# Attention's loads of the next pair's values and constants placed behind the rows of maxima in the same queue, and GpSimd's value copies two slots and one slot later

## The chip, the core and the metric

The kernel runs on one core of a Trainium2 chip. A core has five engines with their own instruction streams (TensorE for matmuls, VectorE, ScalarE, GpSimd and the sync engine SP, which here only issues DMAs) and 16 DMA engines that serve all queues. The metric is the device time of one execution in microseconds. The kernel before takes 3269.28 us, the median of three runs (3265.33 to 3270.79).

## The reference

One layer of a small vision transformer on 64 images: patches are embedded, attention with relative positions is added, then a mixture of experts with a shared network is added. Only the attention matters here:

```python
def _L0_attn_ref(x, Wq, Wk, Wv, u, v, Wo, bo):
    ...
    scores = (term1 + term3 + _rel_shift(term2 + term4)) / jnp.sqrt(jnp.asarray(dk, dtype=x.dtype))
    attn = jax.nn.softmax(scores, axis=-1)
    out = jnp.einsum('bhqk,bhkd->bqhd', attn, V).reshape(B, S, H * dv)
    return out @ Wo + bo
```

There are 64 images of S = 196 tokens, 16 heads of 16 columns each, and 256 model columns. The shifted term brings one key position whose score is a constant of the row ("constants" `c` below), and an image's last rows read the next token's values, which is why values are loaded twice, once shifted by one token.

## The kernel before, in words

The program has three stages: `project` (patches, normalisation, the projections; it writes the stacked queries and keys, the values `v`, the constants `c` and the residual `h0` to HBM), `attend` (the attention, the only stage that the change touches) and the two feed-forward networks. `attend` is fully written out in order by Python loops; no scheduler moves anything.

A **pair** is two images that share their loads; there are 32 pairs. A **slot** is four heads of one image, so an image has four slots and a pair eight, r % 8 = 0 to 7. A slot has two **positions**, c = 0 and 1, one for each half (98 rows) of the image's tokens. Every engine walks the same positions in the same order and does its own share in each; in the code `s` is the slot, `k` the image, `n` the pair, `q` the slot within the image, `g` the image within the pair, and `u` the pair's buffer (two buffers of everything). In one position TensorE does, in this order:

- `stage_v` (L1008, L1012): the probabilities of the slot before times the values `v32`. It waits for GpSimd's masks.
- `stage_s` (L961 to L970): raw scores of the slot six ahead (LAG = 6), from which VectorE takes the row maxima (L892).
- `stage_e` (L985 to L998): the scores again, now with the negated row maximum added by two more rows of the stacks `L` and `U`, so that ScalarE can take the exponential directly (L833, L836). The first of these matmuls, L985, writes `psF`.
- in some positions a transpose or the output projection of the image before.

The two rows in `L` and `U` are the **rows of maxima**, `mrow`. For the next image they come about at q = 2, c = 1 of the present one: VectorE has the 16 heads' maxima one slot earlier, joins them with the constants (L899 to L909), TensorE transposes them (L1032), VectorE copies them to `mrow` (L914), and SP copies them by four small DMAs into `L` and `U` (L723). `stage_e` waits for them at the first position of the next image, one slot and a half later:

```python
if q == 0 and c == 0:
    pe.wait_ge(m_in.sems[g], m_in.at(k, g))
```

So the rows go out at r % 8 = 2 (for the pair's second image, used at r % 8 = 4) and at r % 8 = 6 (for the next pair's first image, used at r % 8 = 0).

SP issues every load and store in one queue, in the order of its own positions, and a wait in it holds back all that follows. For pair n+1 or n+2 it loads the stacks of eight heads in eight DMAs (`load_stacks`, L661 and L667), the constants, the values and the shifted values (`load_tokens`, L683), and `h0` (L687); it stores finished images (L707) and fills a part of the experts' input with zeros (L716, 1152 KB each pair). GpSimd masks the probabilities (L777, L781), and copies the next pair's values from `vraw` into the padded form `v32` in two halves (`values`, L765), each of which waits for the three loads of `load_tokens`. VectorE waits for the same three loads where it joins the next pair's constants, at r % 8 = 5, c = 1.

Of the kernel before, what the change touches and what calls it, by code (L numbers as in the profile page):

```python
# [27 lines left out]
PAIRS = T // PAIR  # L28
# [9 lines left out]
def kind_offset(n, m, kind):  # L38

    return ((n * 2 + m) * KINDS + kind) * KIND_SIZE  # L40
# [53 lines left out]
def known(x, low, high):  # L94

    return not isinstance(x, int) or low <= x < high
# [11 lines left out]
def tiles_of(ap, rows=TILE):  # L108

    return ap.rearrange("(t p) c -> p t c", p=rows)  # L110
# [423 lines left out]
def attend(nc, d):  # L534
# [8 lines left out]
    with stage(nc) as ctx:  # L543
# [6 lines left out]
        def signal(name, per=1):  # L550
            return Signal(nc, ctx, "p2_" + name, per)
# [51 lines left out]
        pv_ok, ot_ok = signal("pv", 2), signal("ot")  # L603
# [17 lines left out]
        def where(i, r):  # L621

            return i * BODY + r, i * 4 + r // 4, i * 2 + r // 8, r % 4, r // 4 % 2, r // 8 % 2

        def positions(eng, position):
            for r in range(-LAG, 0):
                for c in range(2):
                    position(0, r, c)
            for i in range(IMAGES // 4):
                for r in range(BODY):  # L630
                    for c in range(2):
                        position(i, r, c)
            for r in range(4):
                for c in range(2):
                    position(IMAGES // 4, r, c)
# [4 lines left out]
        with nc.Block() as block:  # L640
            @block.sync
            def _(sp):
                for s in (*stacks, tokens_in, h0_in, m_in, h1_out, rinsed):
                    s.open(sp)
                for dst, name in ((ident, "ident"), (never32, "never")):
                    sp.dma_start(dst[:], d[name]).then_inc(masks_in, 16)

                def one_kind(n, m, kind):
                    return bass.AP(d["stack"].tensor, kind_offset(n, m, kind), [[8 * PAIR, DK], [1, 8 * PAIR]])

                def two_kinds(n, m, shift, kind, step):
                    return bass.AP(d["stack"].tensor, kind_offset(n, m, kind) + shift,
                                   [[8 * PAIR, DK], [step, 2], [1, 8 * PAIR]])

                def load_stacks(n, u, m):
                    sp.sem_inc(passed["sp"], 1)

                    half = slice(8 * m, 8 * m + 8)

                    def pairs(dst, r, kind, step, shift=0):  # L660
                        sp.dma_start(dst[u][32 * r:32 * r + 32, half, :],  # L661
                                     two_kinds(n, m, shift, kind, step)).then_inc(stacks[m].sems[u], 16)

                    pairs(L, 0, QH, (QL - QH) * KIND_SIZE)
                    pairs(L, 2, QH, (AH - QH) * KIND_SIZE)
                    pairs(K, 0, KH, 0)
                    sp.dma_start(K[u][64:STACK:2, half, :], one_kind(n, m, KL)).then_inc(stacks[m].sems[u], 16)  # L667
                    pairs(U, 0, QH, (QL - QH) * KIND_SIZE)
                    pairs(U, 2, QH, (BH - QH) * KIND_SIZE + 1)
                    pairs(L, 1, AH, (AL - AH) * KIND_SIZE)  # L670
                    pairs(U, 1, BH, (BL - BH) * KIND_SIZE, 1)

                def load_key_rows(u):
                    table = d["keyrows"]
                    sp.dma_start(K[u][32:64], bass.AP(table.tensor, table.offset,
                                                      [[HEADS * PAIR, DK], [0, 2], [1, HEADS * PAIR]])).then_inc(keys_in[u], 16)
                    sp.dma_start(K[u][65:STACK:2], table[DK:2 * DK]).then_inc(keys_in[u], 16)
                    sp.dma_start(K[u][STACK:ROWS], table[3 * DK:3 * DK + 2]).then_inc(keys_in[u], 16)

                def load_tokens(n, u):  # L680
                    sp.sem_inc(passed["sp"], 1)
                    for dst, name, shift in ((cnext, "c", 0), (vraw, "v", 0), (vnext, "v", 1)):
                        sp.dma_start(dst[u][:], tiles_of(d[name][bass.ds(n * PAIR + shift, PAIR), :])).then_inc(tokens_in.sems[u], 16)  # L683

                def load_h0(n, u):
                    sp.sem_inc(passed["sp"], 1)
                    sp.dma_start(h0[u][:], tiles_of(d["h0"][bass.ds(n * PAIR, PAIR), :])).then_inc(h0_in.sems[u], 16)  # L687

                load_stacks(0, 0, 0)
                sp.wait_ge(corners, 2)  # L690
                load_key_rows(0)
                load_stacks(0, 0, 1)
                load_tokens(0, 0)
                for dst, name in ((wo, "wo"), (bo, "bo")):
                    sp.dma_start(dst[:], d[name]).then_inc(setup, 16)
                load_h0(0, 0)
                load_stacks(1, 1, 0)
                sp.wait_ge(corners, 8)
                load_key_rows(1)
                load_stacks(1, 1, 1)  # L700
                load_tokens(1, 1)
                load_h0(1, 1)

                def store_h1(k, g):
                    sp.wait_ge(h1_ok.sem, h1_ok.at(k))
                    sp.sem_inc(passed["sp"], 1)
                    sp.dma_start(tiles_of(d["h1"][bass.ds(k * S, S), :]), h1[g][:]).then_inc(h1_out.sems[g], 16)  # L707

                sp.wait_ge(zeroed, 1)
                each = ROWS_ALL // PAIRS // 128  # L710

                def position(i, r, c):
                    s, k, n, q, g, u = where(i, r)
                    if c == 0 and r % 8 == 3 and known(n, 0, PAIRS):

                        sp.dma_start(d["xe"][bass.ds(n * (each * 128), each * 128), :].rearrange("(p r) c -> p r c", r=each),  # L716
                                     zero[:].unsqueeze(1).broadcast_to([128, each, C])).then_inc(rinsed.sems[u], 16)
                    if c == 1 and q == 2 and known(k, -1, IMAGES - 1):
                        g1, u1 = (g + 1) % 2, (r + 4) // 8 % 2
                        sp.wait_ge(mrow_ok.sem, mrow_ok.at(k + 1))  # L720
                        for dst in (L, U):
                            for part in range(2):
                                sp.dma_start(dst[u1][STACK + part:STACK + part + 1, :, g1 * S:g1 * S + S],  # L723
                                                     mrow[g1][HEADS * part:HEADS * (part + 1), :]).then_inc(m_in.sems[g1], 16)
                    if c == 1 and q == 0 and known(k, 2, IMAGES + 1):
                        store_h1(k - 2, g)
                    if c == 0 and r % 8 == 0 and known(n, 1, PAIRS - 1):
                        sp.wait_ge(e_ok.sem, e_ok.at(s - 1))
                        load_stacks(n + 1, 1 - u, 1)
                        sp.wait_ge(ev_ok.sem, ev_ok.at(k - 1))  # L730
                        sp.sem_inc(passed["sp"], 1)
                        sp.wait_ge(v32_ok.sem, v32_ok.at(n - 1))
                        load_tokens(n + 1, 1 - u)
                    if c == 0 and r % 8 == 4 and known(n, 1, PAIRS - 1):
                        sp.wait_ge(h1_ok.sem, h1_ok.at(k - 2))
                        load_h0(n + 1, 1 - u)
                    if c == 1 and r % 8 == 6 and known(n, 0, PAIRS - 2):
                        sp.wait_ge(e_ok.sem, e_ok.at(s - 1))
                        load_stacks(n + 2, u, 0)

                positions(sp, position)
                store_h1(IMAGES - 1, 1)
                sp.wait_ge(h1_out.sems[0], h1_out.at(IMAGES - 2, 0))
                sp.wait_ge(h1_out.sems[1], h1_out.at(IMAGES - 1, 1))
                for u in range(2):
                    sp.wait_ge(rinsed.sems[u], rinsed.at(PAIRS - 2 + u, u))

            @block.gpsimd
            def _(pool):
# [34 lines left out]
                def position(i, r, c):  # L784
                    s, k, n, q, g, u = where(i, r)
                    if known(s, 0, SLOTS):
                        clear_masked(s, c)
                    if c == 0 and r % 8 == 3 and known(n, 0, PAIRS - 1):
                        pool.wait_ge(pv_ok.sem, pv_ok.at(s - 4))
                        values(n + 1, 1 - u, 0)  # L790
                    if c == 0 and r % 8 == 5 and known(n, 0, PAIRS - 1):
                        values(n + 1, 1 - u, 1)
                    if c == 0 and r % 8 == 7 and known(n, 0, PAIRS - 1):
                        bias(n + 1, 1 - u, 0)
# [1491 lines left out]
```

## Time and profile before

| | |
|---|---|
| median of three runs | 3269.28 us |
| the profiled execution's own time | 3275.91 us |
| its span in the trace | 3274.2 us |
| TensorE (PE) busy over the span | 2944.4 us (90%) |
| PE's weight loads (PEld) | 2213.8 us (68%) |
| VectorE (DVE) | 2240.8 us (68%) |
| ScalarE (ACT) | 1647.5 us (50%) |
| GpSimd (POOL) | 1875.7 us (57%) |
| DMA queue q1 (all that SP issues) | 430.82 MB, 50.2% of the 16 engines |
| queue q8 (instructions) | 321 packets, 5.26 MB |

The profile comes from one execution, whose span is the time from its first to its last instruction. In the trace, attention lies from about 614 to 1884 us. A row of the view of waits says which engine, at which line, stood idle until which other event, for how long in total, how often, and the longest. In the timeline a row gives the start, the duration, the engine, the line, the operation with output and inputs, how many such instructions were merged, and in square brackets the idle time before it and what ended that. "issue" there means that the profile shows nothing that the engine waited for. PEclk is the TensorE clock that was granted, 1.00 being the full 2.4 GHz and 0.50 being 1.2 GHz.

### The profile page before, as it was taken

The page shows a single profiled execution, that of the slowest core. Times are in us where ns is not written, and L with a number is a line of the kernel's source. Part 1 is how long each engine was busy: PE and PEld are TensorE (multiplying, and loading weights), DVE is VectorE, ACT ScalarE, POOL GpSimd, SP SyncE. Part 2 cuts the span into 40 slices and gives each one's busy share as a digit, 9 for nine tenths or more (in the row PEclk, how much of TensorE's full clock was granted, in tenths as well). Part 3 has the DMA queues.
Part 4 walks back from the last instruction along what each step waited for, and adds up shares of the span by engine and source line. Part 5 has one row for each costly group of instructions (what it writes and reads, how often), then busy time and mean ns, then how long its engine had stood idle before and what let it go on. Part 6 is the DMA issues. An engine that isn't in the chain of part 4 may idle for free. (4 is left out here: it accounts for less than half of the span.)

```text
span 3274.2 us, 106570 instructions
## 1 busy us (share of the span) xinstructions
PE 2944.4 (90%) x43750; PEld 2213.8 (68%) x43835; DVE 2240.8 (68%) x5627; ACT 1647.5 (50%) x3331; POOL 1875.7 (57%) x2093
## 2 busy tenths in 40 slices
PE   7999998399999999999999947799999899999998
PEld 6887777277777777777777712466666666666665
DVE  5888787567777777777777647776333377777775
ACT  5677776156656655656666634444444322222221
POOL 2545455256666666666666634546677156666666
PEclk9999999589999999999999969899999999999999
DMA  5776766636666555556665346333675443778432
GB/s 163 225 217 207 218 206 186 167 109 164 156 160 157 152 147 147 148 156 166 166 165 156 95 138 201 98 78 82 166 176 170 98 82 71 110 112 112 74 57 37
DMA packets 594705, 466.07 MB, mean 142 GB/s; under 512 B 289385, under 2 KB 571549, under 8 KB 593780
## 3 DMA queue, kind: packets, MB, share of 16 engines
q1 hardware_dynamic: 549528, 430.82, 50.2%
q0 software_dynamic: 44736, 29.00, 5.3%
q8 instruction: 321, 5.26, 0.7%
q14 instruction: 120, 0.98, 0.1%
HBM read 230.00 MB, written 212.77 MB: 135 GB/s over the span
## 5 line engine op out<-in xcount | busy, mean ns | idle before, releaser
L2035 POOL DMA_INDIRECT out<-ex_y,ex_rows x248 | 413.2, 1666 | 298.6 <-DVE ex_y L2138 242.2
L892 DVE TENSOR_REDUCE p_mx<-p_psS 98x2 f32<-98x390 f32 (+1 forms) x1024 | 527.6, 557 | 0.0
L833 ACT ACTIVATE p_after<-p_psF 98x392 f32<-98x392 f32 x512 | 254.8, 498 | 475.6 <-PE p_psF L985 465.0
L836 ACT ACTIVATE p_probs<-p_psE 98x392 f32<-98x392 f32 x1024 | 450.1, 496 | 0.8 <-PE p_psE L995 0.8
L777 POOL TENSOR_SCALAR_AFFINE_SELECT p_after<-p_after 98x392 f32<-98x392 f32 x512 | 275.0, 537 | 288.6 <-ACT p_after L833 288.0
L886 DVE COPY_PREDICATED p_psS<-p_later,p_psS 98x62 f32<-98x62 uint32 x1024 | 217.8, 226 | 275.0 <-PE p_psS L967 178.7
L961 PE MATMUL p_psS<-p_K,p_L 96*32 96x96 bf16 (+7 forms) x8192 | 315.8, 226 | 54.6 <-DVE p_later L873 31.6
L781 POOL TENSOR_SCALAR_AFFINE_SELECT p_probs<-p_probs 98x392 f32<-98x392 f32 x512 | 275.0, 537 | 86.7 <-ACT p_probs L836 85.5
L970 PE MATMUL p_psS<-p_K,p_U 96*32 96x194 bf16 (+6 forms) x7168 | 310.0, 219 | 8.8 <-issue 8.8
L1008 PE MATMUL p_psO<-p_probs,p_v 98*32 98x196 f32 x4096 | 292.0, 353 | 2.8 <-issue 2.5
L961 PEld LDWEIGHTS p_psS<-p_K,p_L 96*32 96x32 bf16 (+1 forms) x8192 | 245.3, 96 | 66.0 <-DVE p_later L873 31.7
L1552 ACT ACTIVATE sh_g<-sh_psG,sh_first_b 128x512 f32<-128x512 f32 (+1 forms) x200 | 135.8, 679 | 283.7 <-PE sh_psG L104 273.0
L985 PE MATMUL p_psF<-p_U,p_K 98*98 98x98 bf16 x2048 | 202.8, 223 | 48.9 <-DMA p_U<-p_mrow 47.4
L1528 POOL DMA_INDIRECT scratch_xe<-sh_xs,sh_sidx x196 | 202.8, 1035 | 74.1 <-issue 53.9
L970 PEld LDWEIGHTS p_psS<-p_K,p_U 96*32 96x32 bf16 (+1 forms) x7168 | 235.4, 98 | 12.1 <-issue 11.8
L104 PE MATMUL sh_psG<-sh_xT,sh_first_w1h 128*128 128x512 bf16 (+1 forms) x776 | 230.3, 377 | 12.6 <-DMA sh_blk<-in_blk 11.1
L104 PE MATMUL sh_psY<-sh_first_w2h,sh_gh 128*128 128x256 bf16 x784 | 214.5, 274 | 0.1
L104 PE MATMUL sh_psY<-sh_first_w2h,sh_gl 128*128 128x256 bf16 x784 | 214.4, 274 | 0.0
L104 PE MATMUL sh_psY<-sh_first_w2l,sh_gh 128*128 128x256 bf16 x784 | 214.4, 273 | 0.0
L2072 ACT ACTIVATE ex_g<-ex_psG,ex_first_b 128x512 f32<-128x512 f32 (+1 forms) x128 | 85.7, 669 | 250.0 <-PE ex_psG L104 250.0
L440 POOL TENSOR_TENSOR p_st<-p_k,p_st 128x784 bf16<-128x784 f32 x32 | 53.6, 1677 | 274.6 <-ACT p_st L327 274.6
L985 PEld LDWEIGHTS p_psF<-p_U,p_K 98*98 98x98 bf16 x2048 | 137.7, 128 | 104.4 <-DMA p_U<-p_mrow 52.3
(291 smaller groups left out, 8943.0 us busy)
## 6 DMA issues: line engine op xcount, KB each, us to landing
scratch_stack<-p_st SPq DMA_DIRECT2D x64, 784.0 KB, 6.5
p_L<-scratch_stack SPq DMA_DIRECT2D x192, 196.0 KB, 4.5
p_U<-scratch_stack SPq DMA_DIRECT2D x192, 196.0 KB, 4.4
scratch_xe<-p_zero SPq DMA_DIRECT2D x32, 1152.0 KB, 6.5
p_x<-in_x SPq DMA_DIRECT2D x16, 1344.0 KB, 11.0
p_x<-in_x SPq DMA_DIRECT2D x16, 1008.0 KB, 9.0
p_K<-scratch_stack SPq DMA_DIRECT2D x64, 196.0 KB, 4.4
p_vraw<-scratch_v SPq DMA_DIRECT2D x32, 392.0 KB
```

Of the source, the lines that this page charges most:

```text
L104: last = nc.tensor.matmul(out, a, b, start=start and k == 0, stop=stop and k == len(todo) - 1)
L777: nc.gpsimd.affine_select(after[c][:], after[c][:], pattern=[[0, 4], [-1, TILE]], compare_op=ALU.is_ge, fill=nothing, base=-2, channel_mul ...
L781: nc.gpsimd.affine_select(diagonal, diagonal, pattern=[[0, 4], [1, TILE]], compare_op=ALU.is_ge, fill=nothing, base=0, channel_multiplier= ...
L833: act.activation(after[c][:].rearrange("p h t -> p (h t)"), psF[:, 0:4 * TILE], ACT.Exp, scale=DK ** -0.5).then_inc(p_ok.sem, 1)
L836: act.activation(probs[c][:, b, :], psE[:, b, 0:PAIR], ACT.Exp, scale=DK ** -0.5).then_inc(p_ok.sem, 1)
L886: nc.vector.copy_predicated(own[:, :, OWN + 1:OWN + QUARTER], later[c][:].unsqueeze(1).broadcast_to([TILE, 2, QUARTER - 1]), own[:, :, 0:Q ...
L892: nc.vector.tensor_reduce(mx[g1][:, c, 4 * q1 + 2 * b:4 * q1 + 2 * b + 2], own, AX.X, ALU.max).then_inc(s_max.sem, 1)
L961: last = nc.tensor.matmul(bank[at:at + tall, end - count:end], low[:, cut], key[:, first:first + count], start=True, stop=True)
L970: last = nc.tensor.matmul(bank[at:at + tall, left:left + OWN - row], up[:, cut], key[:, first + row + 2:first + S], start=True, stop=True)
L985: last = nc.tensor.matmul(psF[:, j * TILE:(j + 1) * TILE], K[u][0:ROWS, h][:, mid], U[u][0:ROWS, h][:, mid], start=True, stop=True)
L1008: nc.tensor.matmul(psO[32 * j:32 * j + 32, 0:S], v32[u][:, 2 * g + c, 4 * q + j, :], probs[c][:, j // 2, (j % 2) * S:(j % 2 + 1) * S], sta ...
L2035: nc.gpsimd.indirect_dma_start(out=d["out"], out_offset=bass.IndirectOffsetOnAxis(ap=rows[w][0:height, at:at + 1], axis=0), in_=y[u][0:hei ...
```

## The change

```diff
@@ SP, in position(i, r, c)
                     if c == 0 and r % 8 == 0 and known(n, 1, PAIRS - 1):
                         sp.wait_ge(e_ok.sem, e_ok.at(s - 1))
                         load_stacks(n + 1, 1 - u, 1)
+                    if c == 1 and r % 8 == 2 and known(n, 1, PAIRS - 1):
                         sp.wait_ge(ev_ok.sem, ev_ok.at(k - 1))
                         sp.sem_inc(passed["sp"], 1)
                         sp.wait_ge(v32_ok.sem, v32_ok.at(n - 1))
                         load_tokens(n + 1, 1 - u)
@@ GpSimd, in position(i, r, c)
-                    if c == 0 and r % 8 == 3 and known(n, 0, PAIRS - 1):
-                        pool.wait_ge(pv_ok.sem, pv_ok.at(s - 4))
+                    if c == 0 and r % 8 == 5 and known(n, 0, PAIRS - 1):
+                        pool.wait_ge(pv_ok.sem, pv_ok.at(s - 6))
                         values(n + 1, 1 - u, 0)
-                    if c == 0 and r % 8 == 5 and known(n, 0, PAIRS - 1):
+                    if c == 0 and r % 8 == 6 and known(n, 0, PAIRS - 1):
                         values(n + 1, 1 - u, 1)
```

The three loads of `load_tokens` for the next pair, with their two waits, move in SP's queue from r % 8 = 0, c = 0 to r % 8 = 2, c = 1. In that position the branch for the rows of maxima stands further up in the code, so the rows are issued first and the loads follow them. GpSimd's first copy of the values moves from r % 8 = 3 to 5 and waits for the same event as before (the last use of the buffer); the second moves from 5 to 6. No instruction is added or removed; lines below L729 carry a number one higher in the changed kernel.

SP's queue in the second half of a pair's loads, before: eight stack loads, then the tokens (`p_cnext`, `p_vraw`, `p_vnext`), the store of an image, the rows of maxima, the zeros, `h0`.

```order
L661 DMA p_L<-scratch_stack 32x1x3136
L661 DMA p_U<-scratch_stack 32x1x3136
L683 DMA p_cnext<-scratch_c 98x4x16 [waits p2_ev,p2_v32]
L683 DMA p_vraw<-scratch_v 98x4x256
L683 DMA p_vnext<-scratch_v 98x4x256
L707 DMA scratch_h<-p_h 98x2x256 [waits p2_h1]
L723 DMA p_L<-p_mrow 1x16x196 [waits p2_mrow]
L723 DMA p_L<-p_mrow 1x16x196
L723 DMA p_U<-p_mrow 1x16x196 x2
L716 DMA scratch_xe<-p_zero 1152x1x256
L687 DMA p_h<-scratch_h 98x4x256 [waits p2_h1]
```

The same place now:

```order
L661 DMA p_L<-scratch_stack 32x1x3136
L661 DMA p_U<-scratch_stack 32x1x3136
L707 DMA scratch_h<-p_h 98x2x256 [waits p2_h1]
L723 DMA p_L<-p_mrow 1x16x196 [waits p2_mrow]
L723 DMA p_L<-p_mrow 1x16x196
L723 DMA p_U<-p_mrow 1x16x196 x2
L683 DMA p_cnext<-scratch_c 98x4x16 [waits p2_ev,p2_v32]
L683 DMA p_vraw<-scratch_v 98x4x256
L683 DMA p_vnext<-scratch_v 98x4x256
L716 DMA scratch_xe<-p_zero 1152x1x256
L687 DMA p_h<-scratch_h 98x4x256 [waits p2_h1]
```

The three token loads went from ahead of the store and of the four DMAs with the rows of maxima to behind them, directly ahead of the zeros.

GpSimd's queue from slot r % 8 = 3 to 5, before (`p_v<-p_vraw` are the value copies, `p_after` and `p_probs` the masks of one position):

```order
L781 AFFINE_SELECT p_probs<-p_probs 98x4x98 [waits p2_probs]
L765 COPY p_v<-p_vraw 98x32x16 [waits p2_pv,p2_tokens_in_0]
L777 AFFINE_SELECT p_after<-p_after 98x392 [waits p2_probs]
L781 AFFINE_SELECT p_probs<-p_probs 98x4x98 [waits p2_probs]
L777 AFFINE_SELECT p_after<-p_after 98x392 [waits p2_probs]
L781 AFFINE_SELECT p_probs<-p_probs 98x4x98 [waits p2_probs]
L777 AFFINE_SELECT p_after<-p_after 98x392 [waits p2_probs]
L781 AFFINE_SELECT p_probs<-p_probs 98x4x98 [waits p2_probs]
L809 TENSOR_TENSOR p_attn<-p_num,p_rden 98x256 [waits p2_attnT_in_psum,p2_num]
L777 AFFINE_SELECT p_after<-p_after 98x392 [waits p2_probs]
L781 AFFINE_SELECT p_probs<-p_probs 98x4x98 [waits p2_probs]
L765 COPY p_v<-p_vraw 98x32x16 [waits p2_tokens_in_0]
```

GpSimd's queue from slot 5 to 6 now:

```order
L810 TENSOR_TENSOR p_attn<-p_num,p_rden 98x256 [waits p2_attnT_in_psum,p2_num]
L778 AFFINE_SELECT p_after<-p_after 98x392 [waits p2_probs]
L782 AFFINE_SELECT p_probs<-p_probs 98x4x98 [waits p2_probs]
L766 COPY p_v<-p_vraw 98x32x16 [waits p2_pv,p2_tokens_in_0]
L778 AFFINE_SELECT p_after<-p_after 98x392 [waits p2_probs]
L782 AFFINE_SELECT p_probs<-p_probs 98x4x98 [waits p2_probs]
L778 AFFINE_SELECT p_after<-p_after 98x392 [waits p2_probs]
L782 AFFINE_SELECT p_probs<-p_probs 98x4x98 [waits p2_probs]
L766 COPY p_v<-p_vraw 98x32x16 [waits p2_tokens_in_0]
L810 TENSOR_TENSOR p_attn<-p_num,p_rden 98x256 [waits p2_attnT_in_psum,p2_num]
```

The first copy, which is the first on GpSimd to wait for the loads, now stands where the second one stood.

## Rows read from the trace of the kernel before

**Rows 1.** Windows view, attention's steady part: busy of each engine, PEclk, DMA share.

```profile
core 0: us, PE busy (x) PEld busy (x) DVE busy (x) ACT busy (x) POOL busy (x), PEclk, DMA share, GB/s
690.00:1860.00 1170.00, 1089.74 (x29337) 872.05 (x29335) 867.98 (x2774) 712.90 (x1872) 749.35 (x1267) 0.96 0.59 154
```

**Rows 2.** Waits in 690 to 1860 us: total us, times, longest us.

```profile
PE p_psF L985 <- DMA p_U<-p_mrow: 38.1, 23, 2.6
...
PE p_psS L970 <- issue: 8.8, 7, 2.9
PE p_psO L1012 <- issue: 8.2, 8, 2.0
...
PE p_psS L961 <- DMA p_U<-scratch_stack: 7.2, 16, 1.2
PE p_psS L961 <- issue: 6.1, 5, 2.3
...
PE p_psO L1008 <- issue: 2.5, 4, 1.1
```

**Rows 3.** Timeline of SP's queue around a pair's second image: start, duration.

```profile
1205.50 0.59 SPq L661 DMA_DIRECT2D p_U<-scratch_stack  x1
1206.28 0.42 SPq L683 DMA_DIRECT2D p_cnext<-scratch_c  x1
1206.74 1.60 SPq L683 DMA_DIRECT2D p_vraw<-scratch_v  x1
1208.39 0.46 SPq L683 DMA_DIRECT2D p_vnext<-scratch_v  x1
1208.96 0.39 SPq L707 DMA_DIRECT2D scratch_h<-p_h  x1
1209.39 1.18 SPq L723 DMA_DIRECT2D p_L<-p_mrow  x2
1210.61 1.22 SPq L723 DMA_DIRECT2D p_U<-p_mrow  x2
1211.87 0.60 SPq L716 DMA_DIRECT2D scratch_xe<-p_zero  x1
```

**Rows 4.** Timeline, the first image's rows (1190 us) and the second's (1208 us).

```profile
1190.54 0.24 DVE L914 COPY p_mrow<-p_psM 32x196 bf16<-32x196 bf16 x1
...
1192.59 1.22 SPq L723 DMA_DIRECT2D p_U<-p_mrow  x2
...
1195.60 0.38 PE L985 MATMUL p_psF<-p_U,p_K 98*98 98x98 bf16 x4
...
1208.27 0.24 DVE L914 COPY p_mrow<-p_psM 32x196 bf16<-32x196 bf16 x1
...
1215.77 0.57 PE L985 MATMUL p_psF<-p_U,p_K 98*98 98x98 bf16 x4 [2.32 <-DMA p_U<-p_mrow]
```

**Rows 5.** Timeline of PE, five of its waits on "issue".

```profile
709.53 0.22 PE L961 MATMUL p_psS<-p_K,p_L 96*32 96x64 bf16 x3 [2.30 <-issue]
...
1634.88 0.36 PE L1008 MATMUL p_psO<-p_probs,p_v 98*32 98x196 f32 x2 [0.77 <-issue]
...
1640.49 0.37 PE L1012 MATMUL p_psO<-p_after,p_v 98*32 98x98 f32 x7 [0.51 <-issue]
...
1646.37 0.24 PE L1012 MATMUL p_psO<-p_after,p_v 98*32 98x98 f32 x1 [1.64 <-issue]
...
1760.52 0.28 PE L1012 MATMUL p_psO<-p_after,p_v 98*32 98x98 f32 x2 [2.02 <-issue]
```

**Rows 6.** Windows view between three of these waits (columns as in rows 1).

```profile
1634.88:1640.48 5.60, 5.10 (x127) 4.00 (x127) 3.18 (x9) 2.99 (x8) 3.47 (x6) 1.00 1.01 287
1640.49:1646.36 5.87, 4.24 (x126) 3.37 (x126) 3.38 (x11) 2.77 (x7) 3.27 (x7) 1.00 0.61 182
```

**Rows 7.** Windows view behind the wait of 1215.77 us.

```profile
1215.80:1222.60 6.80, 6.80 (x120) 5.43 (x120) 2.23 (x8) 2.88 (x7) 2.77 (x5) 0.51 0.50 140
```

**Rows 8.** Timeline of GpSimd, the first copy of the values.

```profile
1213.57 0.61 POOL L765 COPY p_v<-p_vraw 98x512 f32<-98x512 f32 x1 [2.16 <-issue]
```

## The prediction

> **What bounds the kernel now.** I read the table of engines first, then the waits of attention alone, then the timeline around the largest wait on TensorE, and last the windows view for the clock. TensorE bounds attention: in the steady stretch from 690 to 1860 us, 30 pairs of images, it is busy 1089.74 of 1170 us while no other engine passes 872 [rows 1], and each other engine's waits there end with TensorE. So a change is worth what it gives back on TensorE. Three things cost TensorE time there. It waits 38.1 us, 23 times, for the rows of maxima; 25.6 us, 24 times in four groups (8.8, 8.2, 6.1, 2.5), on "issue"; and 7.2 us for stacks [rows 2]. And its clock is below full: 0.96 in the mean, so 0.04 x 1170 = 47 us of work are lost to it [rows 1].
>
> The wait for the maxima falls almost only on a pair's second image: 22 of the 23, one pair each, with one exception of 0.65 us. The two timelines show why [rows 3, 4]. For the first image the maxima are copied at 1190.54, the last DMA with them is issued by 1193.81, and TensorE uses them at 1195.60, without waiting, 4.82 us after the copy ends (1190.78). For the second image the copy ends at 1208.51, but SP is still busy with the token loads and a store, issues the rows only from 1209.39 to 1211.83, and they then stand behind 808 KB of values in the rings. TensorE, which arrives at 1215.77 - 2.32 = 1213.45, gets them at 1215.77. Here both the late issue and the bytes ahead are in the way.
>
> Behind the wait the clock falls: in the 6.80 us after 1215.77 it is 0.51, the 1.2 GHz level, although TensorE is busy throughout [rows 7]. Before that stretch the engine had stood still for 2.32 us. Such a stretch costs 3.4 us of work, more than the wait.
>
> **The change, part by part.** *The rows of maxima.* In the sample pair SP ends the stack loads at 1206.09 and the store takes 0.39, so by 1207 it stands at the maxima's wait, and can issue them at 1208.54, 0.85 us earlier than now [rows 3]. With nothing large in front they should land as for the first image, whose 4.82 us after the copy make 1208.51 + 4.82 = 1213.33. TensorE arrives at 1213.45. So the wait goes, with a margin of 0.1 us in the sample that is a lower bound, since the first image did not wait at all. What may remain is the tail of the stack loads, whose last was issued 3 us ahead of the rows. Bounds: 0 (as the first image) to 0.5 us in each of 22 pairs = 11 us; I take 2 us, near the first image's row. Of 38.1 us some 37.4 belong to second images, so this part gives **-35 us**.
>
> *The token loads* now follow the rows, at about 1211.0 instead of 1206.3, and the zeros (1152 KB), `h0` (392 KB) and a store follow at once. Nobody is late for them if they land as before: the last was issued by 1208.85 and GpSimd, waiting, went on at 1213.57, 4.7 us later [rows 3, 8]. That makes 1213.6 + 4.7 = 1218.3. GpSimd's copy now stands two slots after the one at which it arrived at 1213.57 - 2.16 = 1211.41; four slots take 1213.45 - 1195.60 = 17.85 us [rows 4], two take 8.9, so it arrives at 1220.3, 2 us late enough. VectorE's need for the constants comes half a slot later still. The 2.16 us for which GpSimd waits today go too. They were hidden behind TensorE's wait and would not be without it (its masks of slot 3 are used in slot 4), so moving the copies earns nothing by itself but keeps the first gain whole. If the cover is gone (landing over 2 us later), each further us is one us of GpSimd, of which half a slot is again hidden: 0 here, bound +1 us a pair = +30.
>
> *What the maxima's wait has hidden* is the main doubt. The timeline shows three "issue" waits, at 1634.88, 1640.49 and 1646.37, in a pair that has no wait for maxima [rows 5], and between them stand 127 + 127 and 126 + 126 matmuls and weight loads [rows 6]: 254 and 252, the same count within two. Waits that come after equal counts of instructions, whatever the instruction, are waits for the next block of the program itself; one crossing took 5.60 and the next 5.87 us, with the DMA engines at 1.01 and 0.61 of their time. These waits sit in the stretch in which the tokens, zeros and stores move. They are shared out very unevenly: 17 of them, 22.6 us (the first at 709.53, the last at 1760.52), lie in the eight pairs that have no wait for maxima, 2.8 us a pair; the other 22 pairs have 3.0 us together, 0.14 a pair. While TensorE waits for maxima, its next block arrives. Take the wait away, and blocks are waited for in all pairs. Below, the cost is nil (no pair changes); above, all 30 pairs have 2.8 us, 84 us instead of 25.6, **+58 us**. In the new order a pair has one unbroken burst of transfers of about 8.5 us behind the maxima where it had one from 1206 on and another from 1212 on, and of these three waits one or two crossings at most fall into it. So I take half of 2.8, 1.4 us a pair, 42 us, **+16 us**.
>
> Here the Trainium skill speaks for a different result. Its page "Runtime: NRT & Kernel Launch", section "Instruction fetch mechanics", says that instructions are refilled in 16 KiB blocks of 256 while the current block runs, and that this is hidden because issue is slower than the refill. The block size agrees with the counts between the waits [rows 6]; that it is hidden does not, since 0.77, 0.51 and 1.64 us of standing still are on record [rows 5]. By that rule nothing would be uncovered, and the sum would be without its third term.
>
> *The clock.* Lost work follows the standing still that comes in one piece. Now 38.1 + 25.6 + 7.2 = 71 us of waits go with 47 us of lost work. Afterwards 3 + 42 + 7 = 52 us: 47 x 52/71 = 34, a gain of **-13 us**. Bounds: all of it stays, 0, or nearly all goes, -40.
>
> *SP's queue.* The eight loads ahead keep their places, so the stack wait of 7.2 us stays. The rows of the next pair's first image are 20 us further on and nothing of this change is in front of them. GpSimd's second copy, 0.61 us, now stands at slot 6 ahead of the masks, with no wait: nothing.
>
> **Sum**: -35 + 16 - 13 = -32 us, all within attention. The profiled execution took 3275.91 us with a span of 3274.2; it would be 3244. The same difference from the median of 3269.28 gives **3237 us**, 1.0% faster. What a measurement of this kernel tells from no change is about 0.2%, 6.5 us.
>
> **Rivals.**
>
> *The full gain.* Block waits are a consequence of the tokens being in front, not hidden by the wait. For it: in the pair at 1634 us the first two waits fall in the stretch in which the tokens were in flight, and that stretch is now free of them for 4 us. Then they shrink from 25.6 to some 10, the wait goes, and little sets off the clock: 35 + 15 + 35 = 85 us, 3184. The rule of "Instruction fetch mechanics" leads the same way, to 35 + 13 and more. Against it: the same bytes pass, only later.
>
> *An even swap.* TensorE stands as long for its program as it stood for the maxima. With w us of block waits a pair, the balance of waits is -35 + (30w - 25.6), and the clock follows them; it is nil at w = 2.0. For it: the pairs without a wait for maxima show 2.8. Time: 3263 to 3276.
>
> *Slower.* The place is the same crossing of a 256-instruction block, in the burst behind the maxima at slots 3 to 5 of each pair: tokens, zeros, `h0` and a store now run without the gap, and two crossings in a row meet it. All pairs then look like the eight: waits -35 + 58 = +23, and lost clock 47 x (3 + 84 + 7)/71 = 62, +15: +38 us, 3307. It decides from w above 2.0 us. Against it: the eight pairs have their 2.8 us in three crossings, the first of which comes before the point at which the burst can now begin.
>
> *No effect*, because the rows would land no earlier behind the tail of the stacks: the price is up to the whole 35 us not gained, 3269. Against it: the last stack load is issued 3 us before the rows, and stack loads are behind TensorE's needs only by 7.2 us in 16 cases.
>
> **Numbers.** The forecast (3215 to 3257) has 0.5; the full gain (below 3215) 0.2; the swap and no effect together 0.17, of which half would show as faster or slower by a little; slower (above 3276) 0.13. The range that holds 8 in 10 runs from 3182 to 3274; the likeliest case alone spans 3215 to 3257. Faster by over 0.2% is the first two and a part of the third: 0.76; within 0.2%: 0.1; slower: 0.14.
>
> **What would show it.** In the waits, "PE p_psF <- DMA p_U<-p_mrow" should fall from 38.1 us to under 5, and SP's timeline should show the rows right behind VectorE's copy in every pair. GpSimd's copies should show no wait. The "issue" waits on PE should rise from 25.6 to about 42 us and be found in nearly every pair, one each. PEclk over the steady part should be 0.97. If the issue waits stay at 25 or less, the full gain is right; if they pass 64, the swap or the slower case. A wait of VectorE at L900 or of GpSimd at L766, or waits for maxima at the first images, would mean that the tokens are late, which I have priced at nothing.

## The result, and the profile after

The changed kernel takes 3259.59 us (median of 20 runs, 3246.61 to 3273.28), against 3271.92 us for the kernel before in 20 runs beside it (3260.43 to 3290.04). The ratio is 0.996, 95% interval 0.9943 to 0.9977: 12 us faster, clear of noise, but less than half of the 32 us that were forecast, and above the forecast's range of 3215 to 3257.

In the profile after (one execution of 3272.7 us, span 3271.0) the steady stretch of attention reads as follows (the windows view, columns as in [rows 1]):

```profile
690.00:1860.00 1170.00, 1105.17 (x29412) 879.50 (x29401) 874.82 (x2779) 719.34 (x1889) 752.83 (x1279) 0.95 0.56 154
```

and TensorE's waits in it (total us, times, longest us), which answer to [rows 2]:

```profile
PE p_psS L962 <- issue: 13.7, 12, 2.1
PE p_psS L971 <- issue: 10.9, 10, 3.0
PE p_psO L1013 <- issue: 5.9, 6, 2.0
PE p_psF L986 <- issue: 5.9, 4, 2.4
PE p_psE L999 <- issue: 5.2, 3, 2.1
PE p_psS L968 <- issue: 4.7, 2, 3.0
...
PE p_psS L962 <- DMA p_U<-scratch_stack: 3.2, 7, 0.8
...
PE p_psE L996 <- issue: 2.1, 1, 2.1
...
PE p_psF L986 <- DMA p_U<-p_mrow: 1.6, 6, 0.4
...
PE p_psO L1009 <- issue: 1.5, 3, 0.6
```

The wait for the maxima went from 38.1 us to 1.6. With one more of 1.1 us at L1050 the "issue" waits are 51.0 us, where the kernel before has 28.9 over all its lines (the 25.6 of [rows 2] are its four largest groups). The clock is 0.95, where it was 0.96.

One pair shows what was gained and what was given back. The timeline of the changed kernel around the second image's rows, DVE, SP and PE put together (start, duration, what):

```profile
1234.26 0.24 DVE L915 COPY p_mrow<-p_psM 32x196 bf16<-32x196 bf16 x1
...
1234.52 1.17 SPq L723 DMA_DIRECT2D p_L<-p_mrow  x2
1235.73 1.23 SPq L723 DMA_DIRECT2D p_U<-p_mrow  x2
1237.15 0.42 SPq L683 DMA_DIRECT2D p_cnext<-scratch_c  x1
1237.61 0.45 SPq L683 DMA_DIRECT2D p_vraw<-scratch_v  x1
1238.11 1.96 SPq L683 DMA_DIRECT2D p_vnext<-scratch_v  x1
...
1239.32 0.38 PE L986 MATMUL p_psF<-p_U,p_K 98*98 98x98 bf16 x4
...
1240.11 0.61 SPq L716 DMA_DIRECT2D scratch_xe<-p_zero  x1
...
1248.22 0.29 PE L986 MATMUL p_psF<-p_U,p_K 98*98 98x98 bf16 x3 [2.39 <-issue]
```

SP issues the rows 0.02 us after VectorE's copy ends (1234.50), and TensorE uses them 4.82 us after the copy, with no wait. In each of the 31 pairs from 690 to 1860 us SP issues the second image's rows within 0.1 us of the copy; in the kernel before it was more than 0.3 us late in 10 of 30. But 9 us later, within the burst of tokens, zeros, `h0` and a store, TensorE stands still for 2.39 us in the middle of four equal matmuls. And behind it the clock falls, as it fell behind the wait for the maxima [rows 7]:

```profile
1245.70:1248.20 2.50, 0.13 (x1) 0.05 (x2) 2.14 (x9) 0.00 (x0) 0.60 (x2) 1.00 0.93 297
...
1249.80:1253.20 3.40, 3.40 (x61) 2.81 (x60) 1.82 (x5) 0.77 (x3) 0.66 (x2) 0.55 0.00 0
```

The first window is the standing still, with the DMA engines at 0.93 of their time and 297 GB/s; in the second, 1.6 us further on, the DMA engines are idle, TensorE is busy throughout, and its clock is at 0.55, mostly the 1.2 GHz level.

That the "issue" waits are for the program itself can be read from their places. Between two of them in the changed kernel lie 253 + 253 matmuls and weight loads, two blocks, as one block in [rows 6] has 254 and 252:

```profile
1731.76:1742.86 11.10, 9.09 (x253) 7.27 (x253) 6.58 (x20) 5.93 (x17) 6.42 (x11) 1.00 0.60 176
```

If all of TensorE's records (matmuls, weight loads and its sequencer's own) are numbered by their start and the number is divided by 256, every "issue" wait of the steady part leaves the same remainder, 17, or 18 where the late matmul stands right behind its equally late weight load: all 28 of the kernel before's, and all 42 and 52 in two profiles of the changed kernel.

The records of the instruction queue (q8) say the same. The steady part has one 16 KB packet for each such place, within one (231 packets for 231 places in the kernel before, 233 for 232 in the changed one), and each of the 28 and 42 waits ends 1.2 to 1.6 us after such a packet has ended. In the changed kernel a block's packet starts, as a median, 0.8 us after the place before it was passed when nothing else of SP's moved in between, and 2.6 us after it, at most 7.0, when packets of 1024 B did, as those of tokens and zeros are; the packet itself takes 1.1 us. So what comes late is the start of the next block's packet.

### The profile page after: what moved, and what is told of

Its sections match the earlier page's. It is cut to its first block and busy times, and to the rows that moved or that the text cites. A ratio compares the mean times of both kernels' runs of the same rounds, so it can differ in the third digit from the quotient of the medians.

```text
span 3271.0 us, 106570 instructions
## 1 busy us (share of the span) xinstructions
PE 2955.7 (90%) x43750; PEld 2215.5 (68%) x43835; DVE 2246.2 (69%) x5627; ACT 1648.1 (50%) x3331; POOL 1872.4 (57%) x2093
## 5 line engine op out<-in xcount | busy, mean ns | idle before, releaser
L962 PE MATMUL p_psS<-p_K,p_L 96*32 96x64 bf16 (+7 forms) x8192 | 317.8, 225 | 58.2 <-DVE p_later L874 31.3
L971 PE MATMUL p_psS<-p_K,p_U 96*32 96x162 bf16 (+6 forms) x7168 | 312.0, 219 | 11.0 <-issue 10.9
L2073 ACT ACTIVATE ex_g<-ex_psG,ex_b 128x512 f32<-128x512 f32 (+1 forms) x128 | 85.6, 669 | 229.8 <-PE ex_psG L104 229.8
```

The lines of the kernel that those rows point to most:

```text
L962: last = nc.tensor.matmul(bank[at:at + tall, end - count:end], low[:, cut], key[:, first:first + count], start=True, stop=True)
L971: last = nc.tensor.matmul(bank[at:at + tall, left:left + OWN - row], up[:, cut], key[:, first + row + 2:first + S], start=True, stop=True)
```

## The experiments

My theory after the result: the rows of maxima are on time now; the gain is given back as waits for 256-instruction blocks of TensorE's program, which come late while a burst of SP's transfers is queued; and since each is one piece of standing still, the clock falls about as often as before (17 times in the changed kernel's steady part, 18 in the kernel before's). The rivals: GpSimd's part does the work and SP's nothing (or the reverse); TensorE is held by something else, such as the bytes per pair, and whatever wait is taken away comes back as another; the clock term was chance.

### Each half of the change alone

SP's half alone (`sp_only`), the kernel before with this edit:

```diff
                         load_stacks(n + 1, 1 - u, 1)
+                    if c == 1 and r % 8 == 2 and known(n, 1, PAIRS - 1):
                         sp.wait_ge(ev_ok.sem, ev_ok.at(k - 1))
```

> Only SP's part: the token loads behind the rows of maxima, GpSimd's copies where they were (slots 3 and 5). Theory (the values must be copied later because they now land later): GpSimd reaches its first copy about 3 us after the copy of the maxima and the tokens land about 9 to 10 us after it, so GpSimd stands still for some 6 to 7 us a pair instead of 2.4, its masks of slot 3 come late and TensorE waits for them, 2 to 5 us a pair: 3330 to 3420 us. The wait for maxima is gone all the same (under 5 us). Rival (the wait is hidden, GpSimd has room): within 10 us of the changed kernel, about 3260.

Measured: 3407.56 us, ratio 1.0396 (1.0337 to 1.0454). Its largest waits:

```profile
POOL p_v L766 <- issue: 192.0, 27, 8.8
...
PE p_psO L1009 <- POOL p_probs L782: 155.8, 27, 7.6
...
PE p_psF L986 <- DMA p_U<-p_mrow: 2.3, 7, 0.6
...
PE p_psS L971 <- issue: 2.0, 5, 0.6
```

GpSimd stands still 7.1 us a pair for the tokens, and TensorE 5.8 us a pair for GpSimd's masks, a little more than the 2 to 5 expected. The theory holds otherwise: the time lies in its range, and against the changed kernel it costs 148 us to move the loads without the copies. The copies are a condition of the change and not an extra. The "issue" waits are only 5.3 us over all lines here, though the burst is the same: while TensorE stands still for the masks, its next block arrives.

GpSimd's half alone (`pool_only`), the changed kernel with this edit:

```diff
                         load_stacks(n + 1, 1 - u, 1)
-                    if c == 1 and r % 8 == 2 and known(n, 1, PAIRS - 1):
                         sp.wait_ge(ev_ok.sem, ev_ok.at(k - 1))
```

> Only GpSimd's part: copies at slots 5 and 6, tokens loaded where they were. Theory (GpSimd's 72.6 us of waits lay beside TensorE's wait for the maxima): they vanish and the time stays, 0 to -5 us, wait for maxima still 35 to 40 us. Rival (GpSimd's late masks cost time in the kernel before): -8 us or more, which would be most of the 13 us that the whole change gained.

Measured: 3266.12 us against 3270.62, ratio 0.9979 (0.9951 to 1.0007): not told apart from the kernel before. GpSimd's waits for the tokens are gone (the kernel before has the first line below, this one none like it), TensorE's for the maxima are not (second and third line):

```profile
POOL p_v L765 <- issue: 72.6, 30, 3.6
```

```profile
PE p_psF L985 <- DMA p_U<-p_mrow: 38.2, 27, 2.9
PE p_psS L970 <- issue: 10.6, 10, 2.3
```

So nearly all of the 72.6 us of GpSimd's waits were hidden: without them the time is 4 us less, with an interval from 16 us less to 2 us more. By time alone this doesn't exclude the rival of 8 us or more, nor tell this half from the whole change (0.996); what tells them apart are the waits for the maxima, 38.2 us here and 1.6 there.

### The zeros moved into the idle stretch

Both in the changed kernel (`after_zeros_late`) and in the kernel before (`before_zeros_late`):

```diff
-                    if c == 0 and r % 8 == 3 and known(n, 0, PAIRS):
+                    if c == 1 and r % 8 == 5 and known(n, 0, PAIRS):
+                        sp.wait_ge(e_ok.sem, e_ok.at(s))
...
```

> The changed kernel, with the DMA of zeros (1152 KB a pair) moved from slot 3 to slot 5, second position, where SP first waits until TensorE has made that position's scores, so that it runs in the stretch in which the DMA engines are idle. Theory (the gain was given back as waits for 256-instruction blocks, which come late when tokens, zeros, h0 and a store run as one burst): TensorE's issue waits in 690 to 1860 us fall from 51 to 15 to 25 us, the clock rises from 0.95 to 0.97 or 0.98, and the time is 3215 to 3230 us. Rival (TensorE is held back by something else, block waits only show it): issue waits stay near 50 us and the time at 3255 to 3265.

Measured: 3228.54 us against 3270.62, ratio 0.9861 (0.9818 to 0.9903), some 31 us below the changed kernel. The clock is 0.97; the issue waits fell to 36.5 us over all lines, of which the largest are

```profile
PE p_psS L962 <- issue: 14.2, 14, 2.0
PE p_psS L971 <- issue: 7.3, 11, 1.9
```

The direction and the time (3215 to 3230) are the theory's. The waits fell by less than it said (15 to 25): tokens, `h0` and a store still run as one burst, and 23.5 us of the waits end 8 to 18 us behind the copy of the second image's maxima, where the changed kernel has 44.6.

> The kernel before, with the zeros moved in the same way. Theory (same): the wait for maxima stays at 35 to 40 us, since the tokens in front of them stay; the issue waits fall from 29 to about 15 us, the time by 10 to 20 us to 3252 to 3262. Rival (the zeros matter to the maxima too): the wait for maxima falls as well, and the time by 30 us or more.

Measured: 3253.39 us, ratio 0.9927 (0.9903 to 0.9952), 17 us less than the kernel before, as expected. But not by the expected way. The wait for maxima fell too, and the issue waits (31 us over all lines, 28.9 before) did not:

```profile
PE p_psF L985 <- DMA p_U<-p_mrow: 24.8, 22, 2.4
PE p_psS L970 <- issue: 12.4, 8, 3.0
```

The zeros are issued behind the rows, and still TensorE waits 13 us less for the rows without them. I had not expected that. By the landings in the trace the second image's rows land 6.4 us after VectorE's copy on the mean, against 6.8 and 6.7 in two profiles of the kernel before, and SP is late at them in 3 of 31 pairs instead of 10 and 6 of 30. Whether the zeros are the cause is left open: `front_spread` below also has them away from the rows, and there the rows land after 6.7 us and the wait is 32.5 us.

### The same kernels once more

> The changed kernel once more, for a second profile of the same program. The first had 1.6 us of waits for maxima, 51 us of issue waits and a clock of 0.95 in 690 to 1860 us. Theory (one block wait of about 1.7 us in one piece per pair keeps letting the clock fall): issue waits 45 to 60 us, clock 0.94 to 0.96. Rival (the clock of the first profile was chance, and the clock does recover as the prediction had it): clock 0.97 or more with issue waits of 40 to 50 us.

> The kernel before once more. Theory: waits for maxima 35 to 40 us, issue waits 25 to 35 us, clock 0.95 to 0.96, so that the clock lost in before and after is the same within what two profiles scatter. Rival: the clock differs between two profiles of one kernel by 0.02 or more, so that nothing can be said on it from one.

Measured, one execution each: the changed kernel 3262.18 us, the kernel before 3286.83. The steady stretches, the changed kernel's first:

```profile
690.00:1860.00 1170.00, 1094.65 (x29477) 873.17 (x29474) 873.93 (x2786) 719.75 (x1893) 754.79 (x1283) 0.97 0.56 155
```

and the kernel before's:

```profile
690.00:1860.00 1170.00, 1092.28 (x29034) 870.08 (x29034) 860.68 (x2750) 705.44 (x1853) 741.79 (x1256) 0.95 0.58 153
```

The waits repeat well: 36.7 us for the maxima in the kernel before (38.1 the first time) and 2.6 in the changed one (1.6), 32.2 us of issue waits before (28.9) and 58.5 after (51.0). The clock does not: 0.96 and 0.95 before, 0.95 and 0.97 after. The trace's clock records give more digits: 47.8 and 59.7 us of work lost before, 52.9 and 37.5 after. Neither side of `before_again` is met in full: its two profiles differ by 0.010, not by the rival's 0.02. And the changed kernel's 0.97 is above what the theory of `after_again` allowed. But the rival's conclusion stands: a scatter of 12 to 15 us between two profiles can't tell a difference of 13 us.

A larger sample is the clock over whole executions: 0.9535 on the average of the changed kernel's 20 runs, 0.951 to 0.952 in the 54 runs of the kernel before that stand beside the later experiments. That is 0.002 of 3270 us, an estimated 7 us of work that the change gave back; it is only an estimate, as the runs were not made side by side.

### The burst broken up

`after_spread` is the changed kernel with the same transfers at other times, SP waiting for TensorE's scores in between:

```diff
-                    if c == 0 and r % 8 == 3 and known(n, 0, PAIRS):
-                        sp.dma_start(d["xe"][bass.ds(n * (each * 128), each * 128), :].rearrange("(p r) c -> p r c", r=each),
-                                     zero[:].unsqueeze(1).broadcast_to([128, each, C])).then_inc(rinsed.sems[u], 16)
...
+                    for j, (slot, half) in enumerate(((4, 1), (5, 0), (5, 1))):
+                        if r % 8 == slot and c == half and known(n, 0, PAIRS):
+                            sp.wait_ge(e_ok.sem, e_ok.at(s, 3 * c + 3))
+                            sp.dma_start(d["xe"][bass.ds(n * (each * 128), each * 128), :].rearrange(
+                                "(p r) c -> p r c", r=each)[:, j * (each // 3):(j + 1) * (each // 3), :],
+                                zero[:].unsqueeze(1).broadcast_to([128, each // 3, C])).then_inc(rinsed.sems[u], 16)
+                    if c == 0 and r % 8 == 6 and known(n, 1, PAIRS - 1):
+                        sp.wait_ge(e_ok.sem, e_ok.at(s, 3))
+                        sp.wait_ge(h1_ok.sem, h1_ok.at(k - 2))
+                        load_h0(n + 1, 1 - u)
...
-                        load_tokens(n + 1, 1 - u)
+                        load_tokens(n + 1, 1 - u, (0, 1))
-                    if c == 0 and r % 8 == 4 and known(n, 1, PAIRS - 1):
-                        sp.wait_ge(h1_ok.sem, h1_ok.at(k - 2))
-                        load_h0(n + 1, 1 - u)
+                    if c == 0 and r % 8 == 4 and known(n, 1, PAIRS - 1):
+                        sp.wait_ge(e_ok.sem, e_ok.at(s, 3))
+                        load_tokens(n + 1, 1 - u, (2,))
```

> The changed kernel with the burst behind the maxima broken up: constants and values behind the maxima, the shifted values when slot 4's first scores are made, the store, then the zeros in three parts of 384 KB, each after the next half slot's scores, and h0 one half slot later. Same bytes and descriptors. Theory (block waits come from what is queued at once in front of the block): issue waits fall from 51 to under 20 us, the clock to 0.98 or more, time 3170 to 3200 us. Rival (block waits follow the bytes of a pair, or the 256-instruction supply is itself the bound): issue waits 35 us or more, as with the zeros alone moved (36.5), time 3220 or more.

Measured: 3176.77 us against 3276.01, ratio 0.9698 (0.9668 to 0.9728): 99 us faster than the kernel before, and 83 below the changed one. Its steady stretch (attention ends about 90 us earlier, so it is taken to 1780), and its largest waits on TensorE:

```profile
690.00:1780.00 1090.00, 1064.92 (x29579) 852.93 (x29581) 868.43 (x2790) 723.70 (x1908) 758.69 (x1290) 1.00 0.60 166
```

```profile
PE p_psS L970 <- DMA p_U<-scratch_stack: 4.5, 11, 0.7
PE p_psS L970 <- issue: 4.3, 9, 0.8
PE p_psS L979 <- issue: 3.3, 7, 0.8
PE p_psF L994 <- issue: 1.0, 1, 1.0
...
PE p_psF L994 <- DMA p_U<-p_mrow: 0.6, 2, 0.4
```

The same bytes, in 35.5 us a pair instead of 38.4, so it is not bytes that bound it. The issue waits are 11 us in all, none longer than 1.0 us, and the clock is 1.00: it never fell in this stretch. It is the fastest order measured here.

`front_spread` is that kernel with the three token loads back in front, at slot 0:

```diff
-                    if c == 1 and r % 8 == 2 and known(n, 1, PAIRS - 1):
                         sp.wait_ge(ev_ok.sem, ev_ok.at(k - 1))
...
-                        load_tokens(n + 1, 1 - u, (0, 1))
-                    if c == 0 and r % 8 == 4 and known(n, 1, PAIRS - 1):
-                        sp.wait_ge(e_ok.sem, e_ok.at(s, 3))
-                        load_tokens(n + 1, 1 - u, (2,))
+                        load_tokens(n + 1, 1 - u)
```

> The spread kernel (zeros in three parts, h0 at slot 6, GpSimd's late copies) with the three token loads back in front of the rows of maxima, at slot 0: what the change of this study is worth once the burst behind the maxima is broken up. Theory (the change takes the wait for maxima away, and only the burst that it makes gives it back): waits for maxima 25 to 38 us, as with the zeros alone moved; issue waits 15 to 30 us; the clock falls in a third or more of the pairs; time 3225 to 3250 us, so the change is worth 50 to 70 us here against 12 in its own surroundings. Rival (spreading alone does it and the place of the tokens hardly matters): waits for maxima under 15 us, time 3175 to 3200.

Measured: 3255.36 us against 3275.33, ratio 0.9946 (0.9918 to 0.9975), and

```profile
PE p_psF L990 <- DMA p_U<-p_mrow: 32.5, 24, 3.1
PE p_psS L975 <- issue: 12.9, 9, 4.1
```

The waits for maxima are in the expected range, and so are the issue waits, 25.0 us over all lines; the time is 5 us above it. So with the burst broken up the place of the tokens is worth 3255 - 3177 = 78 us (with the shifted values apart, two slots behind the others), more than the 50 to 70 expected, and in the studied change's own surroundings 12. And breaking up alone, with the tokens in front, is worth 20. Each alone pays little, and together they pay 99.

### Fewer, larger descriptors for the zeros

`after_zeros_wide` writes the zeros at the same place from a tile of 9 KB per partition:

```diff
-        zero = sb("zero", [128, C])
+        zero = sb("zero", [128, ROWS_ALL // PAIRS // 128 * C])
...
-                                     zero[:].unsqueeze(1).broadcast_to([128, each, C])).then_inc(rinsed.sems[u], 16)
+                                     zero[:].rearrange("p (r c) -> p r c", c=C)).then_inc(rinsed.sems[u], 16)
```

> The changed kernel, zeros at the same place and of the same bytes, but from a source of 9 KB per partition instead of one KB repeated nine times, so that far fewer and larger descriptors carry them. Theory A (a block waits for the bytes queued in front of it): issue waits stay at 45 to 55 us and the time at 3255 to 3265. Theory B (it waits for a number of descriptors, each of which is 1 KB today): the wait changes, to over 60 us if a fixed number of larger ones stands in front, under 35 us if the fewer descriptors go out faster; time 10 us or more to either side.

Measured: 3266.11 us against 3276.01, ratio 0.9972 (0.9949 to 0.9994), the same as the changed kernel's 0.996. Issue waits 67.7 us over all lines, the largest

```profile
PE p_psS L962 <- issue: 15.6, 13, 3.5
PE p_psS L971 <- issue: 13.4, 14, 3.3
```

The time is theory A's; the waits, 9 us above the larger of the changed kernel's two profiles, are on the side of theory B. This is inconclusive between the two: what it excludes is that fewer descriptors for the zeros would have cured it.

## Why the prediction was right or wrong

**What bounds attention, and the wait for the maxima: right.** The term was -35 us with 2 us left over; two profiles give 38.1 and 36.7 before, 1.6 and 2.6 after, so -35. Of its two reasons, the late issue and the bytes ahead, the bytes carry nearly all: in 20 of 30 pairs of the kernel before the rows were issued less than 0.3 us after the copy and still landed 6.0 to 7.7 us after it, against 4.4 us on the mean in the second profile of the changed kernel. The sample pair, with 0.88 us of late issue, was not the common case. That its 4.82 us came back to the hundredth is chance: in both cases TensorE did not wait, so the number is its own arrival and not the rows'.

**The token loads: right.** GpSimd and VectorE show no wait for them in the changed kernel. That the copies had to move for the gain to stay is shown by `sp_only`, which took 137 us more than the kernel before it. That moving the copies earns nothing by itself fits `pool_only`, within its interval.

**What the maxima's wait has hidden: right in direction, too small in size.** The step that failed is the third term, "so I take half of 2.8, 1.4 us a pair, 42 us, +16 us". Over all lines and 30 pairs the block waits were 51.0 and 58.5 us, 1.7 to 2.0 a pair, against 28.9 and 32.2 before: +24 us. In the burst itself the first profile has 44.6 us in 31 waits (those that end 8 to 18 us behind the copy of the second image's maxima), 1.5 us a pair, close to the 1.4. What was left out are the waits elsewhere, 6 us in the first profile of either kernel, and in the second profile the burst's own were 49.5 us. The place was not the one that the text had in mind either: of the blocks that TensorE reaches 4 to 8 us behind that copy, where it used to stand for the maxima, none is late in the first profile (11.8 us before); they are late further on, where tokens, zeros, `h0` and the store are all queued. That a long wait of TensorE can hide late blocks `sp_only` does show; but most of those that appear here are made by the new burst, for `after_spread` has neither them nor the wait.

**The clock: the rule held as far as it can be read, its input did not.** The rule was that lost work follows the waits, 47 us for 71. With the waits as measured (74 and 71 us before, 56 and 67 after) it would have given some -8 us in place of -13. The clock records give 53.8 us lost before and 45.2 after on the average of two profiles each, -9 us, and the 20 runs an estimated -7. So most of the miss here follows from the step above. That the falls come behind single pieces of standing still the traces do show: each of the 18 and 17 falls in the two first profiles starts within or at most 2.5 us behind one wait of 1.4 us or more in the kernel before, and of 1.0 us or more in the changed one. The reverse does not always hold: a wait of 3.04 us at 1175.7 us in the changed kernel was followed by no fall. And a block wait is as good a piece as the wait that it replaced: 2.39 us at 1248.22 was followed by a fall as 2.32 us at 1215.77 had been. `after_spread` shows where the sum fails as a measure: it still has 16 us of waits, none longer than 1.0 us, and the clock is 1.00, so all of the some 50 us come back.

**The sum.** -35 + 24 - 9 makes -20 us; the medians say -12, with an interval from -19 to -7, and the two pairs of profiled executions -14 on the average. The 6 to 8 us between them are less than two profiled executions of one kernel differ by (3272.7 and 3262.2; 3275.9 and 3286.8), and are not explained further.

**The rivals.** The even swap (3263 to 3276) was nearer the truth than the forecast: block waits of 1.7 to 2.0 us a pair against its break-even at 2.0. The full gain was wrong in this kernel; `after_spread` reached its time (below 3184) once the burst that makes the blocks late was gone: 38 us of waits for maxima, 18 of block waits and some 48 of lost clock make 104, and 99 were measured. There the rule of the Trainium skill on instruction blocks ("Runtime: NRT & Kernel Launch", section "Instruction fetch mechanics"), that fetching is mostly hidden, holds with 11 us of waits in 31 pairs. In the changed kernel it holds by number, with 42 of 232 blocks waited for, but these cost 51 us, four times what the whole change gained, and the measurement decides. The slower case did not come.

## What to carry to other kernels

When a transfer is moved out of the way of an urgent one, look at what it will now stand next to: here 808 KB went from in front of the rows of maxima into one burst with 1.7 MB of zeros, residuals and stores, and two thirds of the 35 us gained were lost to TensorE's own program coming late. Waits on "issue" that recur every 256 instructions are waits for the program; they can be cured by spreading large transfers over the idle stretches with a wait on the consumer's progress, which here was worth 83 us on top of the change. Look for single long pieces of standing still before you price the clock: here 16 us of waits of at most 1.0 us each cost no clock at all. And don't trust one profile for a clock difference of 0.01.

## What the runs showed of the hardware

- TensorE's program comes in blocks of 256 instructions (one 16 KB packet of queue q8 each), and a block can be waited for by up to 3.0 us in the changed kernel and 4.1 in `front_spread` and `after_zeros_wide`. In the pair shown, the DMA engines were at 0.93 of their time and 297 GB/s during such a wait. Spread over the same pair, the same bytes at a DMA share of 0.60 (the changed kernel has 0.58 from 690 to 1780 us) make TensorE wait by 1.0 us at most.
- A block's packet starts 0.8 us (median) after the block before was begun when SP moves nothing, 2.6 us when SP's packets of 1024 B move, and TensorE goes on 1.2 to 1.6 us after it ends.
- The rows of maxima, the same four small DMAs, land 6.8 us after VectorE's copy with 808 KB of loads issued ahead of them and 4.4 us after it without. With the zeros issued 2.5 slots later instead of directly behind the rows, TensorE's waits for the rows fell from 38.1 to 24.8 us, but in `front_spread`, with the zeros away as well, they were 32.5; by what path, and whether the zeros do it, is open.
- The mean clock of attention's steady part differs between two executions of one program by 0.010 and 0.013, 12 and 15 us of TensorE's work.
